# A four-stage image block: the first stage's outputs and the third's kept with positions on the partitions, rw folded into v's weights, loads in parts

**Profile.** One profiled execution on the slowest core, in us unless ns is written; L12 is line 12 of the kernel. 1 busy time (PEld: TensorE's weight loads), 2 busy tenths in 40 slices (PEclk: granted clock), 3 DMA queues, 4 the chain that ended last, 5 costly groups with the idle time before them and its releaser, 6 DMA issues.

```text
span 234.6 us, 1783 instructions; the slowest of 8 cores (229.1 to 234.7 us)
## 1 busy us (share of the span) xinstructions
PE 128.3 (55%) x612; PEld 81.7 (35%) x612; DVE 107.2 (46%) x228; ACT 51.9 (22%) x109; POOL 86.4 (37%) x104
## 2 busy tenths in 40 slices
PE   0288959999999999998997810202202022020230
PEld 0277647777764464454744410000000000000010
DVE  0376386042258784046066553354334443345442
ACT  2273340021075646653101400000000000000002
POOL 9322000000000000016003067777777777777700
PEclk9999997999999999999979975555555555555555
DMA  6950000000000000000000311222111112121102
GB/s 143 267 187 0 3 0 1 0 0 3 1 0 0 0 0 3 0 0 0 3 0 0 101 34 57 54 51 56 56 56 56 52 49 56 56 56 56 51 16 89
DMA packets 4521, 9.46 MB, mean 40 GB/s; under 512 B 1312, under 2 KB 2464, under 8 KB 4384
## 3 DMA queue, kind: packets, MB, share of 16 engines
q0 software_dynamic: 2304, 4.72, 7.2%
q10 hardware_dynamic: 576, 2.65, 3.7%
q1 hardware_dynamic: 1632, 1.97, 3.2%
HBM read 8.22 MB, written 1.11 MB: 40 GB/s over the span
## 4 chain that ended last, share of the span: by engine, by line
PE 47%; issue 34%; DVE 11%; ACT 3%; DMA 3%; DVEq 0%; ACTq 0%
PE psum L401 12%; PE psum L637 5%; PE psum L428 4%; PE psum L329 3%; DMA wa<-in_first 3%; PE psum L500 3%; PE psum L439 2%; PE psum L335 2%; PE psum L451 2%; PE psum L577 2%; PE psum L480 2%; PE psum L472 2%; DVE x L1019 1%; DVE kvt L813 1%; PE psum L521 1%
## 5 line engine op out<-in xcount | busy, mean ns | idle before, releaser
L319 POOL DMA_INDIRECT G<-quad_table,ix x72 | 68.1, 946 | 25.4 <-issue 19.2
L637 PE MATMUL psum<-E,Y 128*128 128x256 f32 x16 | 9.7, 712 | 73.1 <-issue 73.1
L1068 DVE TENSOR_TENSOR G<-G,psum 128x512 f32<-128x512 f32 (+2 forms) x20 | 12.7, 635 | 48.5 <-DMA G<-quad_table,ix 44.6
L294 POOL TENSOR_TENSOR work<-x 128x256 f32<-128x256 f32 x2 | 1.4, 724 | 86.4 <-DVE x L956 86.4
L637 PEld LDWEIGHTS psum<-E,Y 128*128 128x128 f32 x16 | 4.0, 310 | 78.2 <-issue 78.2
L401 PE MATMUL psum<-attn,c 128*128 128x512 f32 x108 | 28.3, 425 | 3.1 <-ACT c L692 2.7
L401 PEld LDWEIGHTS psum<-attn,c 128*128 128x128 f32 x108 | 21.5, 201 | 9.3 <-issue 3.4
L783 ACT ACTIVATE kvt<-psum,bnb,bns 128x256 f32<-128x256 f32 x1 | 0.6, 565 | 90.9 <-PE psum L637 90.9
L1071 DVE TENSOR_REDUCE kvt<-G 128x128 f32<-128x512 f32 (+2 forms) x20 | 18.6, 932 | 0.7
L500 PE MATMUL psum<-xs,identr 128*128 128x512 f32 x44 | 15.5, 449 | 0.0
L329 PE MATMUL psum<-wkvq,xs 128*128 128x256 f32 x24 | 5.1, 400 | 10.3 <-DVE xs L796 10.3
(11 more groups left out here) (226 smaller groups left out, 227.6 us busy)
## 6 DMA issues: line engine op xcount, KB each, us to landing
wt<-in_rest ACTq DMA_DIRECT2D x1, 1371.5 KB, 14.6
G<-quad_table,ix POOLq DMA_INDIRECT x72
G<-in_convs SPq DMA_DIRECT2D x1, 576.0 KB, 13.7
G<-in_convs ACTq DMA_DIRECT2D x1, 576.0 KB, 15.6
xin<-in_x SPq DMA_DIRECT2D x1, 512.0 KB, 7.4
wa<-in_first ACTq DMA_DIRECT2D x1, 385.0 KB, 7.6
quad_table<-work SPq DMA_DIRECT2D x1, 256.0 KB, 2.3
out_x<-res SPq DMA_DIRECT2D x1, 256.0 KB
```

Of the source, the lines that this page charges most:

```text
L319: pool.indirect_dma_start(G[:, k, t, :], None, table, bass.IndirectOffsetOnAxis(ap=ix[:, TAPS * t + k:TAPS * t + k + 1], axis=0)).then_inc ...
L637: mm(bank(2)[:, 0:T * CB], w2d[:, k, :], flipped[k], start=k == 0, stop=k == TAPS - 1).then_inc(S["conv_ps"], 1)
L1068: v.tensor_tensor(four, four, wq[:, a:b, k, :].unsqueeze(3).to_broadcast([128, b - a, 4, CB]), ALU.mult).then_inc(S["gw"], 1)
```

**Timings so far.**

- time, median of 3: 239.97 us (238.91 to 241.24)
- the profiled execution's own time: 240.49 us
- its span on the slowest core, first to last instruction: 234.6 us
- spans of the 8 cores: 229.1 to 234.7 us
- TensorE (matmul) busy: 128.3 us, 55%
- VectorE busy: 107.2 us, 46%
- GpSimd busy: 86.4 us, 37%
- ScalarE busy: 51.9 us, 22%
- chain that ended last: PE 47%, issue 34%, DVE 11%, ACT 3%, DMA 3%

**Computes.**

```python
Q = jnp.einsum('oc,bcn->bon', qw, xf) + qb[None, :, None]
K = jnp.einsum('oc,bcn->bon', kw, xf) + kb[None, :, None]
V = jnp.einsum('oc,bcn->bon', vw, xf) + vb[None, :, None]
Qn = Q / jnp.linalg.norm(Q, axis=1, keepdims=True)
Kn = K / jnp.linalg.norm(K, axis=1, keepdims=True)
Qt = jnp.transpose(Qn, (0, 2, 1))
agg_dom = jnp.einsum('bnk,bk->bn', Qt, Kn.sum(-1))
denom = 1.0 / (n + agg_dom + EPS)
vsum = V.sum(-1)
kv = jnp.einsum('bkn,bcn->bkc', Kn, V)
qkv = jnp.einsum('bnk,bkc->bcn', Qt, kv)
wv = (vsum[:, :, None] + qkv) * denom[:, None, :]
attn = jnp.einsum('oc,bchw->bohw', rw, wv) + rb[None, :, None, None]
h = conv(attn, c1w) + c1b      # 3 x 3, 128 -> 128 channels
h = conv(h, c2w) + c2b         # 3 x 3, 128 -> 128 channels
x1 = h * x + x
...
Mpam = jax.nn.softmax(jnp.einsum('bci,bcj->bij', Fp2, Fp3), axis=-1)
Fpmap = jnp.einsum('bcj,bij->bci', Fp1, Mpam)
x2 = x1 + conv(Fpmap, co_w) + co_b   # 1 x 1, 16 -> 128 channels
```

**Change tried.**

- The image is loaded in two halves, the first weights in two parts; the other weights are issued behind the image on the other queue.
- TensorE multiplies ones while the loads land, and makes the product of v's weights and rw. Values then come with rw in them, and so do their sums, which are made from the sum of x over the positions.
- The normalised keys are multiplied with values and two further columns (1 / |k|, which times the key sum of the same product gives the sums of the normalised keys). The queries are the stationary operand of the next product, so that numerator and denominator come out with positions on the partitions; |q| times the value sums is added in the same bank. A reciprocal of one column for each tile and a multiplication follow, then a transposition back to channels.
- The first convolution is ordered by halves; GpSimd makes the low part of its weights.
- After the softmax, the output product has the unnormalised values as the stationary operand and one column more, for the sums; the first half is done in the loop over the second. Transpositions lead back.

In the diff declarations, renamed semaphores, the lines that leave ScalarE's and VectorE's lists of the first stage, the sum of x on GpSimd and the three products that make the values' sums of it are left out.

```diff
-FIRST = [("kvq", 3 * C), ("kvb", 2 * C), ("rwT", C), ("qb", 1), ("rb", 1)]
-REST = [("ident", C), ("pwT", 3 * R), ("pwS", 3 * 96), ("dww", 27), ("dwb", 3), ("pwb", 3), ("sel", 96),
+FIRST = [("kq", 2 * C), ("vw", C), ("rwT", C), ("qb", 1), ("rb", 1), ("vb", 1), ("ident", C), ("kb", C)]
...
-            sp.dma_start(xin[:], x).then_inc(S["x_in"], 16)
-            sp.dma_start(cstage[0], convs[:, 0:9 * C]).then_inc(S["c_in"], 16)
+            sp.dma_start(half_of(xin, 0), half_of(x, 0)).then_inc(S["x_in"], 16)
+            sp.dma_start(half_of(xin, 1), half_of(x, 1)).then_inc(S["x_in1"], 16)
+            sp.dma_start(cstage[0], convs[:, 0:9 * C]).then_inc(S["c1_in"], 16)
+            sp.wait_ge(S["x_in1"], 16)
+            sp.dma_start(wt[:], rest).then_inc(S["wt_in"], 16)
+            sp.dma_start(cstage[1], convs[:, 9 * C:18 * C]).then_inc(S["c2_in"], 16)
...
+            pool.wait_ge(S["c1h"], 1)
+            g.tensor_tensor(c1[:, 1, :], cstage[0], c1[:, 0, :].bitcast(F32), ALU.subtract).then_inc(S["c1l"], 1)
...
+            def early(n=1):
+                for _ in range(n):
+                    mm(bank(3)[:, 0:256], ones[:], ones[:].unsqueeze(1).to_broadcast([128, 2, 128]), start=True, stop=True)
+            def tile_of(t):
+                return bank(t // 2)[:, 256 * (t % 2):256 * (t % 2) + C + 2]
+            pe.wait_ge(S["zeroed"], 1)
+            early(4)
+            pe.wait_ge(S["wa_in"], 16)
+            mm(bank(6)[:, 0:C], w("vw"), w("rwT"), start=True, stop=True).then_inc(S["wv_ps"], 1)
+            early()
+            pe.wait_ge(S["wb_in"], 16)
+            mm(bank(7)[:, 0:C], vec("vb").to_broadcast([128, 128]), w("rwT"), start=True, stop=True).then_inc(S["vb_ps"], 1)
+            early()
+            pe.wait_ge(S["xh"], 1)
+            early()
+            pe.wait_ge(S["wl"], 2)
+            def keys_values(t):
                 pe.wait_ge(S["xl"], t // HT + 1)
                 if t >= 4:
                     pe.wait_ge(S["kvt_sb"], t - 3)
...
                         lambda i: wkvq[:, i, 0:2 * C]).then_inc(S["kvt_ps"], 1)
             for h in range(2):
+                for t in range(HT * h, HT * h + HT):
+                    keys_values(t)
                 product(bank(4 + h), lambda i: wkvq[:, i, 2 * C:3 * C], lambda i: half_of(xs[:, i, :], h)).then_inc(S["q_ps"], 1)
-            pe.wait_ge(S["zeroed"], 2)
+            def query_norms(b, h):
+                pe.wait_ge(S["qsq"], h + 1)
+                mm(bank(b)[0:1, :], ones[:, 0:1], half_of(qsq, h), start=True, stop=True).then_inc(S["qss_ps"], 1)
+            def value_sums():
...
+            pe.wait_ge(S["vb_sb"], 1)
+            query_norms(7, 0)
...
+            nothing = nm[:].rearrange("p a b -> p (a b)")[:, 0:128]
+            for b in range(4):
+                mm(bank(b), nothing, half_of(xs[:, 0, :], 0), start=True, stop=False)
+            value_sums()
             for t in range(T):
-                pe.wait_ge(S["kn"], t // HT + 1)
-                m = mm(bank(0)[:, 0:C + 1], kvt[:, t, 1 + C:], kvt[:, t, 0:1 + C], start=t == 0, stop=t == T - 1)
-                if t == T - 1:
-                    m.then_inc(S["kv_ps"], 1)
-            for t in range(T):
-                m = mm(bank(1)[:, 0:C], kvt[:, t, 1:1 + C], ones[:], start=t == 0, stop=t == T - 1)
-            m.then_inc(S["ks_ps"], 1)
-
-            pe.wait_ge(S["kv_sb"], 1)
-            mm(bank(2)[:, 0:C], kv[:, 1:1 + C], w("rwT"), start=True, stop=True).then_inc(S["m2_ps"], 1)
-            mm(bank(3)[:, 0:1], w("rwT"), kv[:, 0:1], start=True, stop=True).then_inc(S["m2_ps"], 1)
-            for h in range(2):
-                pe.wait_ge(S["qsq"], h + 1)
-                mm(bank(6 + h), ones[:], half_of(qsq, h), start=True, stop=True).then_inc(S["qss_ps"], 1)
-
-            pe.wait_ge(S["ksr_sb"], 2)
-            pe.wait_ge(S["ql"], 2)
-            pe.wait_ge(S["qh"], 2)
-            for h in range(2):
-                product(bank(h), lambda i: ksr[:, i, :], lambda i: half_of(q[:, i, :], h)).then_inc(S["agg_ps"], 1)
+                pe.wait_ge(S["kn"], 1 if t < HT else 2 + (t - HT) // 2)
+                m = mm(bank(6)[:, 0:C + 2], kvt[:, t, 0:C], kvt[:, t, C:], start=t == 0, stop=t == T - 1)
+            m.then_inc(S["kv_ps"], 1)
+            def vsums(h):
+                pe.wait_ge(S["nrow"], h + 1)
+                for t in range(HT * h, HT * h + HT):
+                    mm(tile_of(t), nrow[0:1, 128 * t:128 * (t + 1)], rrow[:], start=False, stop=False)
+            def mixed_rows(h):
+                pe.wait_ge(S["ql"], h + 1)
+                for t in range(HT * h, HT * h + HT):
+                    for n, (i, j) in enumerate(((0, 0), (0, 1), (1, 0))):
+                        m = mm(tile_of(t), q[:, i, 128 * t:128 * (t + 1)], m2[:, j, :], start=False, stop=n == 2 and t % 2 == 1)
+                    if t % 2:
+                        m.then_inc(S["u_ps"], 1)
+            def turned(h):
+                pe.wait_ge(S["at"], 2 * h + 2)
+                for t in range(HT * h, HT * h + HT):
+                    m = nc.tensor.transpose(bank(6 + h)[:, 128 * (t % HT):128 * (t % HT) + 128], attnT[:, 128 * t:128 * (t + 1)], w("ident"))
+                m.then_inc(S["at_ps"], 1)
+            pe.wait_ge(S["rrow"], 1)
+            vsums(0)
+            pe.wait_ge(S["ql"], 1)
+            query_norms(4, 1)
             pe.wait_ge(S["m2_sb"], 2)
-            pe.wait_ge(S["rvr_sb"], 1)
-            pe.wait_ge(S["wt_in"], 16)
-            for h in range(2):
-                product(bank(2 + h), lambda i: m2[:, i, :], lambda i: half_of(q[:, i, :], h)).then_inc(S["u_ps"], 1)
-
-                pe.wait_ge(S["den"], h + 1)
-                for t in range(HT):
-                    m = mm(bank(4 + h)[:, t:t + 1], half_of(den, h)[0:1, 128 * t:128 * (t + 1)], ones[0:1, 0:1], start=True, stop=True)
-                m.then_inc(S["dcol_ps"], 1)
-            for h in range(2):
-                pe.wait_ge(S["rden"], h + 1)
-                columns_spread(bank(6 + h), h).then_inc(S["rrow_ps"], 1)
-
-            def conv(cw, banks, high, low, done, before=None):
+            mixed_rows(0)
+            vsums(1)
+            turned(0)
+            mixed_rows(1)
+            def first_conv():
+                banks, n = (4, 5), [0, 0]
+                def taps_of(h, dys, i, j):
+                    for dy in dys:
+                        for dx in range(3):
+                            tap = 3 * dy + dx
+                            m = mm(bank(banks[h]), c1[:, i, tap * C:(tap + 1) * C],
+                                   attn[:, j, dy + HR * h:dy + HR * h + HR, dx:dx + W], start=n[h] == 0, stop=n[h] == 26)
+                            n[h] += 1
+                    return m
+                pe.wait_ge(S["c1h"], 1)
+                pe.wait_ge(S["ah"], 1)
+                taps_of(0, (0, 1), 0, 0)
+                turned(1)
+                pe.wait_ge(S["al"], 1)
+                taps_of(0, (0, 1), 0, 1)
+                pe.wait_ge(S["ah"], 2)
+                taps_of(0, (2,), 0, 0)
+                pe.wait_ge(S["al"], 2)
+                taps_of(0, (2,), 0, 1)
+                pe.wait_ge(S["c1l"], 1)
+                taps_of(0, (0, 1, 2), 1, 0).then_inc(S["c1_ps"], 1)
+                taps_of(1, (0, 1, 2), 0, 0)
+                taps_of(1, (0, 1, 2), 0, 1)
+                taps_of(1, (0, 1, 2), 1, 0).then_inc(S["c1_ps"], 1)
...
-            def mixed(g):
-                pe.wait_ge(S["U"], g + 1)
-                if g == 0:
+            def mixed(g, pair):
+                pe.wait_ge(S["U"], 1 if g == 0 else 2 + pair)
+                if g == 0 and pair == 0:
                     pe.wait_ge(S["mx"], T)
-                for t in range(HT):
-                    m = mm(bank((3, 0)[g])[:, t:t + 1], half_of(U, g)[:, 128 * t:128 * (t + 1)], w("den"), start=True, stop=True)
-                m.then_inc(S["scol_ps"], 1)
-                mm(bank((6, 2)[g]), w("coT"), half_of(U, g), start=True, stop=True).then_inc(S["z_ps"], 1)
-
-            def sums_spread(g):
-                pe.wait_ge(S["rec"], g + 1)
-                columns_spread(bank((7, 3)[g]), 2 + g).then_inc(S["z_ps"], 1)
+                if g == 1:
+                    pe.wait_ge(S["zs"], pair + 1)
+                for t in (2 * pair, 2 * pair + 1):
+                    m = mm(bank(2 + pair)[:, 256 * (t % 2):256 * (t % 2) + C + 1], half_of(U, g)[:, 128 * t:128 * (t + 1)], coden,
+                           start=True, stop=True)
+                m.then_inc(S["zt_ps"], 1)
+            def back(g, pair):
+                pe.wait_ge(S["zs"], 2 * g + pair + 1)
+                if g == 1 and pair == 0:
+                    pe.wait_ge(S["x2"], 1)
+                b = (6, 7)[pair * g]
+                for t in (2 * pair, 2 * pair + 1):
+                    m = nc.tensor.transpose(bank(b)[:, 128 * t:128 * (t + 1)], half_of(rec, g)[:, 128 * t:128 * (t + 1)], w("ident"))
+                m.then_inc(S["zb_ps"], 1)
...
                 transposed(1, j)
```

(204 more changed lines are left out.)

100 lines of the change are left out of this document (43 added, 57 removed).

**After the run.** Faster: a run takes 4.3% less time than it did.

The changed kernel takes 228.55 us (median of 4 runs, 227.87 to 229.06) against 239.44 us of the kernel before in the same comparison (237.15 to 241.24, 4 runs): 0.957 of it, with a 95% interval of 0.950 to 0.965. The span of the slowest core goes from 234.7 to 224.7 us. Now and then an execution runs in a slower state of the chip; the ratios leave such executions out, the medians don't.

The account below looks back on a forecast made before the run. The prediction took one chain of dependent work to bound the slowest core's time. Its terms, 3 - 0.6 + 6 + 3 = 11.4 us less 1.4 for new waits, gave 230.0 us, with 226 to 236 as the range.

Parts of the forecast that it names:

- The loads: Start of the kernel: loading in parts and issuing larger loads after x gains 3 us, less 0.6 for folding rw.
- The first stage's stretch: From normalised keys to first convolution: new products, evictions, reciprocals and transpositions take about 8.5 us, not 14.75; 6 us gained.
- The third stage: Last values product to merged statistics: first half in the loop and no spreading leave about 4.8 of 7.8 us; 3 gained.
- The danger from the clock: Convolutions: TensorE, busy sooner, gets less clock; one at half clock adds about 13 us, giving 243. Slower by over 1%: 0.04.
- the forecast sum of 10.0 us: Whole kernel: gains of 3 - 0.6 + 6 + 3 = 11.4 us, with 1.4 us taken off for new waits.
- 1.4 us taken off for new waits: Deduction from the summed gain for new waits on VectorE and GpSimd, which now splits the convolution's weights.

**Why the time fell, and where the prediction held.**

**Main cause.** The first stage between the first key product and the first convolution: 23.74 us before, 17.07 after on the slowest cores, 6.67 of the 10.0 us by which the span shrank (5.96 in the mean of the eight cores). Two runs bear this out, though none puts that stretch alone back as it was. With only the third stage put back, the kernel still takes 0.966 of the time before, and with only the loads put back 0.954. And with eight products that the change had removed put back in the first stage, their result unread, the kernel took 2.1 us longer, and they stood in the chain of waits with their whole 1.98 us: TensorE's list sets the pace of that stretch, so work taken out of the list is time gained. (In that run's profiled execution two of the eight cores also had less clock for some us from about 25 and 28 us on; on the six others the stretch was 2.2 us longer, 0.2 of it from slower first key products.)

**What the 6.67 us are made of.** 2.92 are idle time of TensorE (3.33 before, 0.41 after). 2.71 of the idle time before stood right ahead of the first convolution, while VectorE and ScalarE finished all of the attention's output. Putting the convolution's old order back alone brought 0.81 us of idle time back there, delayed the stages behind it by 1.5 us in the mean of the cores, and the kernel took 229.98 us; what the rest of the idle time owes to the work in pairs and halves ahead of it was not tested by itself. 3.75 are busy time. Of these about 1.7 are no saved work but a faster pace: the 24 key and value products took 5.46 us before and 2.31 + 1.69 = 4.00 after, the six query products 1.98 and 1.74. Without the products of ones the twelve first key products took 2.9 us again on all cores and the stretch 1.1 us more in the mean, so most of that pace is theirs. The other 2.0 us are the products that went, less those that came.

**The loads.** The prediction counted 3 us for loading in parts, less 0.6 us for folding rw into v's weights: 2.4 us. This step failed: the first key product starts at 10.31 us on the slowest core, at 10.21 before, and 0.17 us sooner in the mean of the eight cores. The first part of the weights does land 1.2 us sooner in the mean (the copy that waits for it starts at 6.51 us, at 7.71 before). But from that copy to the first key product it now takes 2.95 us in place of 1.92: the product with rw and its split stand in between, and TensorE's list has the product with v's bias and products of ones ahead of the key products. On the slowest core the bias product waits for the second part, which lands at 8.3 us, when all of it had landed before. The first part has two thirds of the bytes (256 of 385 KB) and landed there 6.5 us after its issue, the whole 7.5 us before: the time did not shrink with the bytes, which the 3 us would have needed. With the loads alone put back the first key product started 0.9 us later; that is about what the parts and the later issue of the other weights are worth, a third of what was counted. The Trainium skill, "DMA: Bandwidth & Descriptors", section "Queues, rings and completion order", says that each DMA engine takes turns between the queues that have work for it. The trace agrees so far that on the slowest core the image's halves and both parts of the first weights, issued together on two queues, all landed 6.1 to 7.1 us after their issue.

**The first stage's stretch.** Predicted 6 us, measured 6.67 on the slowest core and 5.96 in the mean. The prediction put the part from the normalised keys' product to the convolution at 8.5 us in place of 14.75, and on the slowest core it is 8.50 (18.88 to 27.38 us). That is luck in part, for it is made of other things. It counted evictions, a reciprocal and a multiplication as part of the 8.5 us; in the trace all of it is TensorE's list. The 24 products of 130 columns took 2.8 us and not 3.5, while the key and value product (2.1), the value sums (2.2) and the second half's norms (1.0) are in it too. Ahead of that part the faster pace, 1.7 us, on which the prediction did not count, is mostly used up by norms, cleared banks and sums that now stand before the key and value product.

**The third stage.** Predicted 3 us; 1.95 from the last values product to the merged statistics and 0.63 ahead of it, 2.6 in all. With that stage alone put back, 2.0 and 0.5 us came back in the mean of the cores and the kernel took 231.79 us. The term's 4.8 us for the remaining chain were 5.85: a copy by ScalarE, the output products, 1.0 us of a later stage's bias products, transpositions, an addition and the statistics follow one another. VectorE's reciprocals and multiplications ended 0.35 us before the bias products did, so these, which come first in TensorE's list, held the transpositions up.

**The danger from the clock.** The prediction named as the strongest way to a slower kernel that TensorE, busy sooner, would be granted less clock under the convolutions. The opposite came. Before, on the slowest core (from and to, length, busy us and instructions, granted clock):

```profile
30.00:34.00 4.00, 1.29 (x13) 0.93 0.00 0
34.00:36.00 2.00, 2.00 (x5) 0.50 0.01 4
```

Four of the eight cores had such a fall under the first convolution, and it took 14.7 to 14.9 us on them and 13.4 to 13.5 on the others. These had stood idle just as long (core 6 was busy for 1.30 of the same 4 us), so the gap does not always bring the fall. After, TensorE has no gap there, the granted clock is 1.00 under that convolution on all eight cores, and it takes 13.8 to 13.9 us, transpositions included. The slowest core gained 0.81 us by it, for which the prediction had no term.

**The sum.** The predicted 230.0 us lay near the measured 228.55, and the forecast sum of 10.0 us equals the 10.0 by which the slowest span shrank, but by terms that err in opposite ways, which is luck: 2.5 us too much for the start, 0.4 too much for the third stage, 0.7 too little for the first stage's stretch, nothing for the convolution's 0.8, and 1.4 us taken off for new waits, of which the slowest core shows 0.41 us (for VectorE's split of the image's second half).

**What to carry to other kernels.**

Where one engine's list stands in the chain of waits without a gap, cost a change by what leaves and enters that list. Elsewhere first ask what the engine waits for: of the 6.7 us here nearly half was idle time, and starting the next stage on the half that was ready ended a good part of it. A transfer split in two helps only if the first real work needs the first part alone; anything ahead of it in the in-order list that needs the second part hands gain back: here 0.9 us were left of the 3 counted. Products that only keep TensorE busy must last until the real work begins: with a gap behind them half of the cores began it at the slow pace.

**What the runs showed of the hardware.**

The granted clock reads 1.00 from the start of every trace here, but the first products run at half the pace. Without the products of ones twelve products of 128x256 took 2.9 us on all eight cores at a granted clock of 1.00, and 1.65 to 1.80 us once TensorE had worked for a while; in the changed kernel the eight instructions of ones at 1.0 us took 0.47 us each, later ones 0.26 (four in 1.03 on cores 1, 3 and 4). So by the durations TensorE starts at its lower level (1.2 GHz), and the record shows the level only from its first fall on. The Trainium skill, "TensorE: Matmul & The Clock Gate", section 'Part 1: The HAM clock gate (the "warmup" mystery)', says that "the default state is throttled, and activity releases the throttle". The durations here agree with it; the granted clock's first readings of 1.00 do not.

Gaps of TensorE showed both ways. Behind products of ones that ended at 4.8 us and an idle stretch of 2.4 us, the granted clock read 0.51 from 8.0 to 11.3 us on core 6; cores 0, 2 and 7 had the like, cores 1, 3, 4 and 5 had no fall in the record. On core 5 the pace was low all the same (four instructions of ones in 1.74 us at 8.9 us), and with the loads as before three cores without a recorded fall took 2.7 to 2.9 us for twelve key products. With twice the products of ones no core had the fall, not even the one that still stood idle for 1.6 us.

The clock also fell where TensorE had not stood idle for long. In the kernel with the key sums added the granted clock was 0.5 for almost 7 us on two of the eight cores, from 28 us on core 4 and from about 25 us on core 6, where TensorE was busy throughout; in the one with the convolution's old order it was 0.5 for some 3 us on cores 1 and 5, with TensorE busy for 3.8 and 3.7 of the 4 us before. No run here tells why.
